# Householder loop: products on the live corner, more idle products, the norm by GpSimd and two columns by ScalarE

### What does this kernel compute?

```python
degv = A.sum(axis=0) + A.sum(axis=1) - jnp.diagonal(A)
dinv = jax.lax.stop_gradient(degv ** (-0.5))
Lap = jnp.diag(degv) - A
Ln = dinv[:, None] * Lap * dinv[None, :]
_, U = jnp.linalg.eigh(Ln)
agg = jnp.einsum('vn,bvd->bnd', U, features)
h = jax.nn.relu(agg @ W1 + b1)
...
return jnp.einsum('nv,bvd->bnd', U, z) + z
```

### What was edited?

Four things change, all within the Householder loop. The product y, the copy of the matrix into PSUM and the two outer products take only the columns (and, in three coarse sizes, the rows) that are still live. The norm is the power 0.5 on GpSimd, and nbeta is made from it by a sign that VectorE prepares beside it; reciprocal and product of the norm fall away. The columns x and v are made on ScalarE, v behind the copy of the matrix, and the scaling of r moves ahead of that copy. From step 30 on, two idle products stand between p and r where there was none, and three instead of two ahead of the outer products. The lists of names of semaphores and of tiles are left out below.

```diff
--- before.py
+++ after.py
@@ -49,7 +49,15 @@
 
 WARM_COLUMNS = 256
 WARM_ENTRY = 14
+LIVE_FROM = 30
+WARM_BESIDE_Q, WARM_BEFORE_U = [0, 2], [2, 3]
 WARM_SOLVES, WARM_SIGNS, WARM_TAIL, WARM_END, WARM_LAST = 76, 12, 18, 6, 3
+
+
+def live_rows(j):
+
+    first = j + 2
+    return slice(0 if first < 64 else 64 if first < 96 else 96, N)
 
 
 def count_rows(wide):
...
@@ -197,14 +205,12 @@
             for j in range(STEPS):
                 n = j + 1
 
-                pool.wait_ge(hh["x"], n)
-                G.tensor_tensor(c["alpha"][:, :], rowx[j % 2][:, j + 1:j + 2], nudges[:, N:N + 1], ALU.add)
-                pool.wait_ge(hh["xsum"], n)
-                G.tensor_tensor(c["xcol"][:, :], c["xsum"][:, :], nudges[:, j + 1:j + 2], ALU.add).then_inc(hh["xcol"], 1)
+                pool.wait_ge(hh["sq"], n)
+                G.tensor_tensor(c["norm"][:, :], c["s2"][:, :], keep.half_power[0:N, 1:2], ALU.pow).then_inc(hh["norm"], 1)
 
                 pool.wait_ge(hh["nbeta"], n)
-                pool.wait_ge(hh["xcol"], n)
-                G.tensor_tensor(rowx[j % 2][:, j + 1:j + 2], c["alpha"][:, :], c["nbeta"][:, :], ALU.add).then_inc(hh["v0"], 1)
+                G.tensor_tensor(rowx[j % 2][:, j + 1:j + 2], c["alpha"][:, :], pivot_pair[:, 0, j:j + 1], ALU.add)\
+                    .then_inc(hh["v0"], 1)
                 if j:
                     turn_q(j - 1)
                 pool.wait_ge(hh["vcol"], n)
@@ -256,24 +262,27 @@
                 if j:
                     pe.wait_ge(hh["mat"], j)
                 pe.wait_ge(hh["xcol"], n)
-                nc.tensor.matmul(ps_y[0:N, 0:N], c["xcol"][:, 0:1].to_broadcast([N, N]), mat[:, 0:N],
+                nc.tensor.matmul(ps_y[0:N, j + 1:N], c["xcol"][:, 0:1].to_broadcast([N, N]), mat[:, j + 1:N],
                                  start=True, stop=True).then_inc(hh["y"], 1)
 
                 pe.wait_ge(hh["vcol"], n)
                 nc.tensor.matmul(ps_p[0:N, 0:N], vcols[j % 2][:, 0:1].to_broadcast([N, N]), mat[:, 0:N],
                                  start=True, stop=True).then_inc(hh["p"], 1)
+                warm(WARM_BESIDE_Q[j >= LIVE_FROM])
 
                 if j:
                     pe.wait_ge(hh["qt"], j)
                 nc.tensor.matmul(ps_r[0:N, 0:N], vcols[j % 2][:, 0:1].to_broadcast([N, N]), qt[:, :],
                                  start=True, stop=True).then_inc(hh["r"], 1)
 
-                nc.tensor.matmul(ps_m[0:N, 0:N], ident[0:N, 0:N], mat[:, 0:N], start=True, stop=False)
-                warm(2)
+                corner, left = live_rows(j), slice(j + 2, N)
+                nc.tensor.matmul(ps_m[corner, left], ident[0:N, corner], mat[:, left], start=True, stop=False)
+                warm(WARM_BEFORE_U[j >= LIVE_FROM])
                 pe.wait_ge(hh["u"], n)
                 pe.wait_ge(hh["vn"], n)
-                nc.tensor.matmul(ps_m[0:N, 0:N], vn_row[:, :], u_row[:, 0:N], start=False, stop=False)
-                nc.tensor.matmul(ps_m[0:N, 0:N], u_row[:, :], vn_row[:, 0:N], start=False, stop=True).then_inc(hh["upd"], 1)
+                nc.tensor.matmul(ps_m[corner, left], vn_row[:, corner], u_row[:, left], start=False, stop=False)
+                nc.tensor.matmul(ps_m[corner, left], u_row[:, corner], vn_row[:, left], start=False, stop=True)\
+                    .then_inc(hh["upd"], 1)
                 warm(3)
 
             pe.wait_ge(hh["mat"], STEPS)
@@ -358,12 +367,20 @@
             prep.act_minus(act)
             A = nc.scalar.activation
 
-            def root(j):
-
-                act.wait_ge(hh["sq"], j + 1)
-                A(c["norm"][:, :], c["s2"][:, :], ACT.Sqrt, bias=keep.half_power[0:N, 4:5]).then_inc(hh["norm"], 1)
-
-            root(0)
+            def column(j):
+
+                act.wait_ge(hh["xsum"], j + 1)
+                A(c["xcol"][:, :], c["xsum"][:, :], ACT.Identity, bias=nudges[:, j + 1:j + 2]).then_inc(hh["xcol"], 1)
+
+            def vector_column(j):
+
+                act.wait_ge(hh["nbeta"], j + 1)
+                act.wait_ge(hh["xcol"], j + 1)
+                A(vcols[j % 2][:, :], ident[0:N, j + 1:j + 2], ACT.Identity, bias=c["xcol"][:, 0:1],
+                  scale=pivot_pair[:, 0, j:j + 1]).then_inc(hh["vcol"], 1)
+
+            column(0)
+            vector_column(0)
             for j in range(STEPS):
                 n = j + 1
                 rest, left = slice(j + 1, N), slice(j + 2, N)
@@ -371,15 +388,17 @@
                 act.wait_ge(hh["vy"], n)
                 A(ys[:, rest], ps_y[0:N, rest], ACT.Copy, scale=pair_inv[:, 0:1]).then_inc(hh["ys"], 1)
                 A(vn_row[:, rest], rowx[j % 2][0:1, rest], ACT.Copy, scale=pair_inv[0:1, 1:2]).then_inc(hh["vn"], 1)
-                if j + 1 < STEPS:
-                    root(j + 1)
-
-                act.wait_ge(hh["upd"], n)
-                A(mat[:, left], ps_m[0:N, left], ACT.Copy).then_inc(hh["mat"], 1)
 
                 act.wait_ge(hh["r"], n)
                 act.wait_ge(hh["vcn"], n)
                 A(q_add[:, :], ps_r[0:N, 0:N], ACT.Copy, scale=c["vcn"][:, 0:1]).then_inc(hh["qm"], 1)
+                if j + 1 < STEPS:
+                    column(j + 1)
+
+                act.wait_ge(hh["upd"], n)
+                A(mat[:, left], ps_m[0:N, left], ACT.Copy).then_inc(hh["mat"], 1)
+                if j + 1 < STEPS:
+                    vector_column(j + 1)
 
             front.act_begin(act)
             for number, section in enumerate(SIDE_OF):
@@ -468,39 +487,35 @@
                 rest = slice(j + 1, N)
                 x, nxt = rowx[j % 2], rowx[1 - j % 2]
                 first = x[:, j + 1:j + 2]
-                off, ab = pivot_pair[:, 0, j:j + 1], pivot_pair[:, 1, j:j + 1]
+                nbeta, ab = pivot_pair[:, 0, j:j + 1], pivot_pair[:, 1, j:j + 1]
 
                 dve.wait_ge(hh["x"], n)
+                V.tensor_scalar(c["sign"][:, :], first, 0.0, -0.5, ALU.is_ge, ALU.add).then_inc(hh["sign"], 1)
                 V.scalar_tensor_tensor(junk[:, rest], x[:, rest], 1.0, x[:, rest], ALU.mult, ALU.mult,
                                        accum_out=c["s2"][:, :]).then_inc(hh["sq"], 1)
                 V.scalar_tensor_tensor(junk_x[:, rest], x[:, rest], 1.0, ident[0:N, rest], ALU.mult, ALU.mult,
                                        accum_out=c["xsum"][:, :]).then_inc(hh["xsum"], 1)
-                V.tensor_scalar(c["sign"][:, :], first, 0.0, -0.5, ALU.is_ge, ALU.add).then_inc(hh["sign"], 1)
-
-
+
+
+                dve.wait_ge(hh["sign"], n)
+                V.tensor_scalar(c["back"][:, :], c["sign"][:, :], -4.0, None, ALU.mult)
                 dve.wait_ge(hh["sq"], n)
-                V.scalar_tensor_tensor(c["mask"][:, :], first, first, c["s2"][:, :], ALU.mult, ALU.is_ge)
-
-                dve.wait_ge(hh["sign"], n)
-                V.tensor_tensor(c["s2sign"][:, :], c["s2"][:, :], c["sign"][:, :], ALU.mult).then_inc(hh["s2sign"], 1)
+                V.scalar_tensor_tensor(c["mask"][:, :], first, first, c["s2"][:, :], ALU.mult, ALU.is_ge).then_inc(hh["way"], 1)
+                V.tensor_scalar(c["twice"][:, :], c["sign"][:, :], 2.0, None, ALU.mult).then_inc(hh["way"], 1)
+                V.tensor_scalar(c["alpha"][:, :], first, NUDGE, None, ALU.add)
+                dve.wait_ge(hh["way"], 3 * j + 2)
+                V.scalar_tensor_tensor(c["way"][:, :], c["mask"][:, :], c["back"][:, 0:1], c["twice"][:, :],
+                                       ALU.mult, ALU.add).then_inc(hh["way"], 1)
+                V.scalar_tensor_tensor(c["s2m"][:, :], c["mask"][:, :], HUGE, c["s2"][:, :], ALU.mult, ALU.add)
+                dve.wait_ge(hh["way"], 3 * j + 3)
                 dve.wait_ge(hh["norm"], n)
-                V.reciprocal(c["inv"][:, :], c["norm"][:, :])
-                V.tensor_tensor(c["nsign"][:, :], c["norm"][:, :], c["sign"][:, :], ALU.mult).then_inc(hh["nsign"], 1)
-                dve.wait_ge(hh["s2sign"], n)
-                V.tensor_scalar(c["turn"][:, :], c["mask"][:, :], -2.0, 1.0, ALU.mult, ALU.add)
-                V.scalar_tensor_tensor(c["s2m"][:, :], c["mask"][:, :], HUGE, c["s2"][:, :], ALU.mult, ALU.add)
-                dve.wait_ge(hh["nsign"], n)
-                V.scalar_tensor_tensor(c["nbeta"][:, :], c["s2sign"][:, :], c["inv"][:, 0:1], c["nsign"][:, :],
-                                       ALU.mult, ALU.add).then_inc(hh["nbeta"], 1)
+                V.scalar_tensor_tensor(nbeta, c["norm"][:, :], NUDGE, c["way"][:, :], ALU.max, ALU.mult).then_inc(hh["nbeta"], 1)
 
                 dve.wait_ge(hh["nbeta"], n)
-                dve.wait_ge(hh["xcol"], n)
-                V.scalar_tensor_tensor(vcols[j % 2][:, :], ident[0:N, j + 1:j + 2], c["nbeta"][:, 0:1], c["xcol"][:, :],
-                                       ALU.mult, ALU.add).then_inc(hh["vcol"], 1)
-                V.scalar_tensor_tensor(ab, c["alpha"][:, :], c["nbeta"][:, 0:1], c["s2m"][:, :],
-                                       ALU.mult, ALU.add)
```

(12 more changed lines are left out.)

### Where does the old version spend its time?

How to read it: one execution, slowest core, us unless ns; L and a number is a source line. 1 busy time by engine, 2 the same in 40 slices (tenths; PEclk the granted TensorE clock), 3 DMA queues, 4 the chain that set the end, 5 groups by cost and what they waited for, 6 DMA issues and landing times. The chain is left out here.

```text
span 830.6 us, 15524 instructions; the slowest of 8 cores (812.6 to 830.6 us)
## 1 busy us (share of the span) xinstructions
PE 748.3 (90%) x3960; PEld 528.6 (64%) x3960; DVE 649.5 (78%) x4407; ACT 337.4 (41%) x1070; POOL 201.7 (24%) x709
## 2 busy tenths in 40 slices
PE   8899999999999999657686888999999999999897
PEld 5666666676777777444534654567766766776485
DVE  7999999999999999999998855643675367546515
ACT  3444444444444444464616023433343324433321
POOL 3555555554444444230201000000000000000000
PEclk9999999999999999878687678888999999999999
DMA  8500000000000000012100030000003000300101
GB/s 172 123 1 2 2 2 2 2 2 2 2 2 2 2 2 2 12 40 66 38 1 0 1 96 0 1 1 0 1 1 95 0 2 4 92 1 0 48 1 48
DMA packets 11219, 18.06 MB, mean 22 GB/s; under 512 B 2441, under 2 KB 3075, under 8 KB 11131
## 3 DMA queue, kind: packets, MB, share of 16 engines
q1 hardware_dynamic: 11131, 17.07, 8.1%
HBM read 13.14 MB, written 3.93 MB: 21 GB/s over the span
## 5 line engine op out<-in xcount | busy, mean ns | idle before, releaser
L63 PE MATMUL hh_warm<-idle 128*128 128x256 bf16 x682 | 122.0, 287 | 0.0
L63 PEld LDWEIGHTS hh_warm<-idle 128*128 128x128 bf16 x682 | 60.6, 103 | 19.2 <-issue 0.4
L372 ACT ACTIVATE y_scaled<-hh_y,off_and_ab_inv 120x119 f32<-120x119 f32 (+58 forms) x118 | 36.7, 311 | 74.1 <-DVE junk_y L508 74.1
L1434 POOL TENSOR_TENSOR rs<-ve,half_power 120x1 f32<-120x1 f32 x16 | 8.8, 548 | 231.8 <-DVE ve L1791 231.8
L658 DVE SCALAR_TENSOR_TENSOR pivot_table<-q_inv,fold_noff,pivot_table 120x12 f32<-120x12 f32 (+1 forms) x354 | 64.5, 224 | 0.0
L275 PE MATMUL hh_matrix<-u_row,vn_row 1*120 1x120 f32 x236 | 55.4, 314 | 8.3 <-DVE u_row L528 5.2
L364 ACT ACTIVATE hh_c_norm<-hh_c_s,half_power 120x1 f32<-120x1 f32 x118 | 34.8, 295 | 61.7 <-DVE junk L474 61.7
L655 DVE RECIPROCAL q_inv<-pivot_table 120x12 f32<-120x12 f32 (+1 forms) x354 | 59.6, 209 | 0.1
L275 PEld LDWEIGHTS hh_matrix<-u_row,vn_row 1*120 1x120 f32 x236 | 33.5, 179 | 39.0 <-DVE u_row L528 39.0
L195 POOL TENSOR_TENSOR qt<-qt,q_add 120x120 f32<-120x120 f32 x118 | 53.3, 452 | 12.2 <-ACT q_add L382 5.8
L259 PE MATMUL hh_y<-mat_a,hh_c_xcol 120*120 120x120 f32 x236 | 55.6, 318 | 0.4 <-POOL hh_c_xcol L203 0.4
(11 more groups left out here) (495 smaller groups left out, 2097.2 us busy)
## 6 DMA issues: line engine op xcount, KB each, us to landing
front_x<-in_x SPq DMA_DIRECT2D x1, 3840.0 KB, 24.0
x<-in_x SPq DMA_DIRECT2D x16, 240.0 KB, 5.4
out<-x SPq DMA_DIRECT2D x16, 240.0 KB, 2.6
raw<-in_L_gnn_W_lang SPq DMA_DIRECT2D x1, 1024.0 KB, 6.6
raw<-in_L_gnn_W_grav SPq DMA_DIRECT2D x1, 1024.0 KB, 5.5
raw<-in_L_gnn_W_O SPq DMA_DIRECT2D x1, 1024.0 KB, 7.2
raw<-in_L_gnn_W_V SPq DMA_DIRECT2D x1, 1024.0 KB, 10.2
w<-in_L_gnn_W SPq DMA_DIRECT2D x2, 256.0 KB, 24.3
```

Source lines behind the costliest of these rows:

```text
L63: nc.tensor.matmul(bank[:, 0:WARM_COLUMNS], idle[:, 0:P], idle[:, 0:WARM_COLUMNS], start=True, stop=True)
L372: A(ys[:, rest], ps_y[0:N, rest], ACT.Copy, scale=pair_inv[:, 0:1]).then_inc(hh["ys"], 1)
```

### How long did it take before?

| | before |
|---|---|
| device time, median of 3 runs | 823.04 us |
| lowest and highest of these | 820.68 and 833.64 us |
| span of the profiled execution (slowest core) | 830.6 us |
| spans of the 8 cores in it | 812.6 to 830.6 us |
| PE busy in the span | 748.3 us (90%) |
| DVE busy | 649.5 us (78%) |
| ACT busy | 337.4 us (41%) |
| POOL busy | 201.7 us (24%) |
| window 180 to 240 us: PE and DVE busy, granted clock | 58.43 and 58.09 us, 1.00 |

### What did the forecast say?

The prediction took two nearly tied loops, matrix and scalar, in 118 serial full-clock steps as the bound. 30 steps times 0.08 plus 88 times 0.22 gave 22 us off 823: 801, plus 2 for queues: 803 us, range 788 to 819.

### Did it help?

The kernel now needs 3.8% more time.

The changed kernel takes 853.58 us (median of 4 runs, 851.52 to 853.78) against 822.4 us before (4 runs): ratio 1.038, 95% interval 1.037 to 1.040. It is slower by 31 us.

A forecast was written before the change was run, and what follows sets the result against it.

The forecast's parts named there:

- the 118 steps are work at full clock: Householder loop: the prediction's premise that all 118 steps are serial work at full clock, the middle one taking 2.62 us.
- the idle products only as a cost on TensorE: Three more idle products a step from step 30, counted against the change at about 0.12 us each.
- 0.22 us a middle step and 0.35 a late one: Estimated saving from narrower outer products, matrix copy and product y; almost nothing in the first steps.
- a gain in one loop alone is capped by the other: Claim that two loops through each step are nearly tied, so shortening only one gains no more than the other allows.
- the matrix loop: Loop through a step: row update, two outer products, matrix copy, product y, y's scaling, next update.
- the scalar loop: Loop through a step: row update, sum of squares, norm, nbeta, pivots, reciprocals, finishing on VectorE just as y is ready.
- 0.2 earlier: Reciprocals on VectorE: expected some 0.2 us sooner, as column v and one more operation leave VectorE.
- 0.08 later by nbeta: nbeta expected about 0.08 us later: GpSimd's power takes 0.55 us against ScalarE's root at about 0.3, less reciprocal and product.
- The strongest way to slower: ScalarE's v after the copy, p, idle products and r become the longest loop, 2.75 us in 88 steps: about 834 us.
- 0.12 over today's step: Excess per step claimed for the slower case, in which the queue through v, p and r takes 2.75 us.
- its 2.38: Step length in us the prediction expected to hold, with p, r and idle products reaching L275 as row u is ready or after.
- the forecast gain of 20 us: Whole kernel: 22 us expected off 823, with 2 taken back for the queues, giving 803 us.

### Why was the prediction wrong?

The main cause of the slower kernel is TensorE's clock. The products of the live corner stream fewer columns, and with them TensorE stays at 1.2 GHz from the second Householder step at the latest until one to four steps after the larger idle counts begin at step 30 (the weight load of y takes 319 ns there and 180 at full clock), where the kernel before had come to 2.4 GHz by 37 us on every core, and by 21 us on the profiled one. Put alone into the kernel before, the narrower products took it from 822 to 907 us, with the long loads on all eight cores to the end of the loop. With the full width put back in steps 0 to 29 alone, those steps fell from 113.9 to 87.6 us; with the larger idle counts from step 0, the products as narrow as changed, the kernel took 831.6 us instead of 853.6. The rest, 4 to 8 us, is the moved scalar work, which alone took 826.5 us.

Point by point:

- The prediction said that the 118 steps are work at full clock, and carried that over to the changed kernel. This is the step that failed, and it cost the most: 24.6 us in steps 0 to 29 and 4.1 in the ten behind them. It counted the idle products only as a cost on TensorE, and the streamed columns only as a gain. The trace of before had a hint that was not asked for: the loads of y were still at 0.51 us a pair in the first steps and fell to 0.28 at a time that differed by core, at 21 us on the profiled one and at 17 to 37 us on the others. The first step takes 3.69 us in one kernel and 3.68 in the other.
- It gave the narrower products 0.22 us a middle step and 0.35 a late one. They gave nothing that shows. With them, more idle products and the old scalar work, at full clock, steps 12 to 24 take 2.89 to 2.82 us as before, and the product y lies ready for 0.66 us in the middle of the loop. With the new scalar work, step 66 takes 2.71 us at full width and few idle products, and 2.71 at live width and many. The prediction had said that a gain in one loop alone is capped by the other; it then took the matrix loop's gain in full, as if the scalar loop would give the same, although its own terms for the scalar loop (0.2 earlier, and 0.08 later by nbeta) leave 0.12 if the one is counted against the other.
- It took the scalar loop to give that: nbeta 0.08 later, the reciprocals some 0.2 earlier. At the same width of 51 columns the trace after shows, against before: row update to sum of squares 0.42 against 0.36 (a sign now stands ahead of it); sum of squares to nbeta 0.94 against 0.84; nbeta to the product with y 0.64 against 0.80; from there to the next update 0.71 against 0.62. The step grew from 2.62 to 2.71. So nbeta came 0.16 after its old place instead of 0.08, 0.10 of it by the power and 0.06 by the sign. From nbeta the reciprocals did come 0.18 sooner (0.54 us against 0.72), but from the row update only 0.02 sooner (1.90 against 1.92), not 0.2. The last stage was left out: v on ScalarE takes 0.39 us where VectorE took 0.24, p starts at 235.21 and ends at 235.68, VectorE's next operation on p (nh, at 235.80) waits for it, and the row update stands behind nh on VectorE.
- The strongest way to slower was put on the queue from v through p, the idle products and r, at 834 us. Column v did not wait for the matrix copy (which ended at 234.64) but for nbeta (ended at 234.74; v starts at 234.77). The queue on TensorE exists: the row u is ready at 233.65 and the first outer product starts at 233.99, where the two stood 0.06 us apart before. Most of the matrix loop's gain went there: y ends 1.89 us after the row update, against 1.94 before. Even so it ends 0.11 us before VectorE takes it up, and with full products and few idle ones the steps have the same length to 0.01 us. The prediction's 0.12 over today's step is 0.13 by its own figures (2.75 less 2.62), and its 2.38 is 2.40; neither changes the sum. The mechanism of the outcome was none that the prediction named.
- So 803 us missed 853.6 by about 51. In the traces, in which the loop grew by 34.4 us where the times grew by 31, the parts are 28.7 us in steps 0 to 39, nearly all of it clock; 5.8 us of longer steps behind them; and the forecast gain of 20 us, which did not come.

What stays open: the split of the 0.09 us a step between power and column v is an estimate. With v put back on VectorE the way to nbeta stayed as long (1.38 us), the last stage fell back to 0.62 and the step took 3.03 us, because VectorE's operation for the pivot met GpSimd's subtraction for Q there and took 0.47 us instead of 0.21; without that the step would be about 2.78, which speaks for the power and against v. Nor do the runs show which property of the narrower products holds the clock down. In the third step, by which five of the eight cores of before had come to full clock, y still takes 117 of 120 columns, and it also starts at another column. Yet after the first step none of the eight cores came to full clock in the first 30 steps of the changed kernel or of the one with the narrower products alone, where all eight did by 42 us in the three kernels that have full width there and a step of 2.8 to 2.9 us at full clock. Width is not all either: with v back on VectorE the products were full, nearly all of the first 30 steps took 3.2 us and more, and on all eight cores the clock rose and then fell again for a step or a few at a time (loads of y at 0.28, then 0.5 us a pair again; 0.74 to 0.83 on record between 40 and 120 us on the profiled core).

### What carries over to other kernels?

In a serial loop whose TensorE clock hangs on idle products, a narrower product is no saving by itself: ask of each cut in streamed columns whether the clock still rises, and put the idle products in with the cut, from the first step on (831.6 us here, against 853.6 with them from step 30). Read the clock from the length of an instruction whose shape didn't change, here the weight load of 120x120, and not from the granted clock alone. When two loops through a step are tied, count a gain only where both give it, and write out each stage of both loops with the wait that ends it; an in-order engine's wait for one input (nh for p) stands before all that it issues next.

### What did the runs show of the hardware that was not expected?

- A core can run a whole loop at 1.2 GHz while its granted clock reads 1.00: loads of 319 ns instead of 180 on core 3 in the kernel with the live columns alone, beside a record of 0.50 on core 1 with the same loads and the last row update at nearly the same time (419.4 and 419.1 us).
- PE busy of 60.00 of 60 us went with the low clock (180 to 240 us of that core), and 58.43 of 60 with the full one (180 to 240 us before). Busy time on the page doesn't say which clock a stretch has.
- GpSimd's 0.44 us subtraction stretches a VectorE operation of two tiles on one column from 0.21 to 0.47 us when it starts 0.01 or 0.02 us behind it (54 of 54 steps), and not at all when it starts 0.05 us or more behind it (0 of 60). A part of the loop that finished earlier brought them together and cost 0.26 us a step: 848.7 us with narrower products, more idle ones and nothing else changed, 27 us over before.
- GpSimd's power on one column takes 0.548 us in the loop and VectorE takes its result up 0.11 us later (234.47 to 234.58).
